# Second attention of a two-layer tower: class-key scores with the keys as weights and 64 queries moving in four column tiles

### What does this kernel compute?

```python
def _L1_attn_ref(x, Wq, bq, Wk, bk, Wv, bv, Wo, bo):
    q = (x @ Wq.T + bq).reshape(b, s, NHEADS, DK)
    k = (x @ Wk.T + bk).reshape(b, s, NHEADS, DK)
    v = (x @ Wv.T + bv).reshape(b, s, NHEADS, DV)
    w = jnp.einsum('bshd,bzhd->bhsz', q, k)
    w = w / jnp.sqrt(jnp.float32(DV))
    w = jax.nn.softmax(w, axis=-1)
    vw = jnp.einsum('bhsz,bzhd->bshd', w, v)
    vw = vw.reshape(b, s, NHEADS * DV)
    out = vw @ Wo.T + bo
    return out
```

### What does the change do?

The class-key scores are computed the other way round. Before, for each group and half of the queries, 128 queries (128 rows x 128) were the weights and 4 columns of the key, one for each head, moved: 128 matmuls, queries on the partitions of the result. Now the class keys of one sequence and set are the weights, 128 rows x 32 columns of which 4 are not zero, at a place that depends on `te`; 64 queries (two runs of 32) move, and the four sets accumulate into the same 32 rows. Four column tiles, one for each 32 of the 128 queries, write to four quarters of the partitions; again 128 matmuls. Their results have heads on partitions, and VectorE turns the bank of 512 columns in 32x32 blocks into `a_nsc`, which takes the place of the negation. The sign goes into the key block, which four operations with a factor of -1 write in place of one; GpSimd clears that block, now eight times as large, beforehand.

```diff
--- before.py
+++ after.py
@@ -288,8 +288,8 @@
             self.a_qc = sb(second, "a_qc", [P, 4, NB, 32])
             self.a_kc = sb(second, "a_kc", [P, 4, NB, 32])
             self.a_vc32 = sb(second, "a_vc32", [P, NB, 4, 32])
-            self.a_kblk = sb(second, "a_kblk", [P, 4, NB, 4])
-            self.a_nsc = sb(second, "a_nsc", [P, 256])
+            self.a_kblk = sb(second, "a_kblk", [P, 4, NB, 32])
+            self.a_nsc = sb(second, "a_nsc", [P, 2 * NB, 32])
             self.a_vc = sb(second, "a_vc", [P, 2, D])
             self.a_ec = sb(second, "a_ec", [P, 2, 256])
             self.a_pcq = sb(second, "a_pcq", [P, 2, T])
@@ -768,7 +768,7 @@
             own.did(e.memset(self.a_v_all[:, :, :, 272:288], 0.0))
             own.did(e.memset(self.a_nm[:], 0.0))
             if L == 1:
-                for m in (self.a_qc, self.a_kc, self.a_vc32):
+                for m in (self.a_qc, self.a_kc, self.a_vc32, self.a_kblk):
                     own.did(e.memset(m[:], 0.0))
             own.wait()
             if L == 1:
@@ -909,12 +909,11 @@
 
                 images_ready(e, NB - 1)
                 e.wait_ge(S["cls_kept"], 1)
-                for n in range(GROUPS):
-                    b, te = divmod(n, 4)
-                    for i in range(QT):
-                        at = 8 * n + 4 * i
-                        m = e.matmul(SB[3][:, at:at + 4], a_q[:, te, b * 256 + 128 * i:b * 256 + 128 * i + P], self.a_kblk[:, te, b],
-                                     start=True, stop=True)
+                for b in range(NB):
+                    for te in range(4):
+                        here = a_q[:, te, b * 256:b * 256 + 256].rearrange("p (i j x) -> p j i x", i=QT, j=4)
+                        for j in range(4):
+                            m = e.matmul(SB[3][ROWS[j], 64 * b:64 * b + 64], self.a_kblk[:, te, b], here[:, j], start=te == 0, stop=te == 3)
                 m.then_inc(S["cls_scores"], 1)
 
             def far_ends(bank, width):
@@ -1219,11 +1218,13 @@
                                         heads[:, te].unsqueeze(1).to_broadcast([P, NB, 16]), ALU.mult)
                     kcls = a_k[:, :, CLS:CLS + NB]
                     e.tensor_copy(self.a_kc[:, :, :, 0], kcls)
-                    e.tensor_tensor(self.a_kblk[:], kcls.unsqueeze(3).to_broadcast([P, 4, NB, 4]),
-                                    self.const("rowof").unsqueeze(1).unsqueeze(1).to_broadcast([P, 4, NB, 4]), ALU.mult).then_inc(S["cls_kept"], 1)
+                    for te in range(4):
+                        m = e.scalar_tensor_tensor(self.a_kblk[:, te, :, 4 * te:4 * te + 4], kcls[:, te].unsqueeze(2).to_broadcast([P, NB, 4]), -1.0,
+                                                   self.const("rowof").unsqueeze(1).to_broadcast([P, NB, 4]), ALU.mult, ALU.mult)
+                    m.then_inc(S["cls_kept"], 1)
             if full:
                 e.wait_ge(S["cls_scores"], 1)
-                e.tensor_scalar(self.a_nsc[:], SB[3][:, 0:256], -1.0, None, ALU.mult).then_inc(S["negated"], 1)
+                e.transpose(self.a_nsc[:].rearrange("p n c -> p (n c)"), SB[3]).then_inc(S["negated"], 1)
                 e.wait_ge(S["negated"], 1)
 
             def maximum(n):
@@ -1240,7 +1241,7 @@
                 e.wait_ge(S["max"], MAXIMA * n + MAXIMA)
                 if full:
                     nm = self.a_nm[:, s, :, 0:4]
-                    first = self.a_nsc[:, 8 * n:8 * n + 8].rearrange("p (i r) -> p i r", r=4)
+                    first = self.a_nsc[:, 2 * (n // 4):2 * (n // 4) + 2, 4 * (n % 4):4 * (n % 4) + 4]
                     e.tensor_tensor(nm, nm, first, ALU.min).then_inc(S["negated"], 1)
                     e.wait_ge(S["negated"], n + 2)
                 if n >= 4:
```

### What did one profiled run look like?

The page is one execution under the profiler, slowest core; times in us unless marked ns, Lnnn a source line. Parts: engine busy times, 40 slices in busy tenths (PEclk is TensorE's granted clock), DMA queues, the critical chain, the costliest instruction groups (busy, mean ns, idle before and its releaser), DMA issues.

```text
span 1637.9 us, 30266 instructions
## 1 busy us (share of the span) xinstructions
PE 1283.5 (78%) x10957; PEld 1058.0 (65%) x10957; DVE 872.8 (53%) x2113; ACT 493.0 (30%) x929; POOL 656.4 (40%) x624
## 2 busy tenths in 40 slices
PE   0043978888549999999999997898998737889960
PEld 0042965556338998998988986894555526778960
DVE  6688556662664333333333356626884465545552
ACT  0001445552323222222232222314553033334420
POOL 3873311233335555646650133400333116463534
PEclk9985989999779999999999998778999868999985
DMA  6332000111224232333330112000111103344423
GB/s 196 83 73 70 2 1 17 31 36 38 78 82 141 84 113 92 112 90 116 112 97 14 36 46 72 2 1 3 32 44 30 28 23 119 115 149 137 142 62 113
DMA packets 67175, 115.96 MB, mean 71 GB/s; under 512 B 14240, under 2 KB 48156, under 8 KB 66652
## 3 DMA queue, kind: packets, MB, share of 16 engines
q0 software_dynamic: 21248, 62.74, 12.5%
q1 hardware_dynamic: 45340, 48.14, 9.8%
q10 hardware_dynamic: 448, 3.15, 0.9%
HBM read 80.62 MB, written 26.81 MB: 66 GB/s over the span
## 4 chain that ended last, share of the span: by engine, by line
PE 68%; DVE 11%; POOL 7%; DMA 5%; issue 4%; ACT 3%; SPq 1%; DVEq 0%; POOLq 0%; ACTq 0%
PE psAll L1572 23%; PE psAll L1600 14%; PE psAll L902 4%; PE psAll L937 4%; PE psAll L1586 4%; PE psAll L957 4%; PE psAll L993 4%; PE psAll L1018 3%; DVE s_p L497 2%; POOL rows_in L1668 2%; POOL n_rows L1716 2%; PE psAll L916 1%; PE psAll L952 1%; PE psAll L896 1%; ACT a_e L1107 1%
## 5 line engine op out<-in xcount | busy, mean ns | idle before, releaser
L1572 PE MATMUL psAll<-w_hi,e_x 128*128 x800 | 268.7, 401 | 10.2 <-issue 10.2
L1600 PE MATMUL psAll<-w_hi,e_hl 128*128 (+1 forms) x1368 | 270.2, 287 | 2.7 <-issue 1.6
L1600 PEld LDWEIGHTS psAll<-w_hi,e_hl 128*128 128x128 f32 x1368 | 222.0, 192 | 5.4 <-issue 3.3
L1600 PE MATMUL psAll<-w_lo,e_hl 128*128 (+1 forms) x684 | 194.0, 284 | 0.0
L1572 PEld LDWEIGHTS psAll<-w_hi,e_x 128*128 128x128 f32 x800 | 151.1, 189 | 39.9 <-issue 10.9
L1748 DVE TENSOR_TENSOR e_h<-e_act,psAll 128x512 f32<-128x512 f32 x114 | 78.3, 687 | 180.0 <-PE psAll L1572 172.4
L1107 ACT ACTIVATE a_e<-psAll 128x512 f32<-128x512 f32 x256 | 138.8, 604 | 111.4 <-PE psAll L957 111.3
L1572 PE MATMUL psAll<-w_lo,e_x 128*128 x400 | 156.9, 392 | 0.0
L1698 POOL TENSOR_TENSOR w_lo<-w_stage,w_hi 128x1024 fp32r<-128x1024 f32 x64 | 153.1, 2393 | 5.4
L1636 ACT ACTIVATE e_hl<-psAll 128x512 fp32r<-128x512 f32 x171 | 96.2, 596 | 172.8 <-PE psAll L1586 170.8
L1600 PEld LDWEIGHTS psAll<-w_lo,e_hl 128*128 128x128 f32 x684 | 131.6, 192 | 2.2
(11 more groups left out here) (251 smaller groups left out, 2374.1 us busy)
## 6 DMA issues: line engine op xcount, KB each, us to landing
w_stage<-in_ffn POOLq DMA_DIRECT2D x64, 512.0 KB, 4.1
e_rows<-rows_in SPq DMA_DIRECT2D x80, 128.0 KB, 3.2
rows_out<-e_y SPq DMA_DIRECT2D x80, 128.0 KB, 2.2
a_R<-inv_dram POOLq DMA_DIRECT2D x64, 128.0 KB, 2.7
w_stage<-in_ffn SPq DMA_DIRECT2D x16, 512.0 KB, 4.0
rows_in<-s_zero SPq DMA_DIRECT2D x1, 5120.0 KB, 18.4
a_q<-a_mt SPq DMA_DIRECT2D x256, 1.0 KB
s_c<-in_s_c SPq DMA_DIRECT2D x4, 512.0 KB, 8.6
```

The lines of the kernel that those rows point to most:

```text
L1572: m = e.matmul(psS[:, bank, :], x(z, dt), w_of(a, PW * j + (PW // DT) * dt + 512 * c, 512), start=k == 0, stop=k == 2 * DT + 1)
L1600: m = e.matmul(psY[:, 0, 0:D], self.e_hl[:, z, at], w_of(a, O2 + D * (4 * c + f), D), start=c == 0 and f == 0 and k == 0, stop=c == HALVES ...
```

### How fast was the old version?

| | |
|---|---|
| median of 3 runs | 1640.82 us (1639.61 to 1642.02) |
| the profiled execution, its own time | 1639.73 us |
| its span in the trace | 1637.9 us |
| TensorE busy, matmuls | 1283.5 us, 78% of the span |
| TensorE busy, weight loads | 1058.0 us, 65% |
| VectorE busy | 872.8 us, 53% |
| ScalarE busy | 493.0 us, 30% |
| GpSimd busy | 656.4 us, 40% |
| mean granted TensorE clock | 0.911 of full speed |

### Faster or slower?

Faster: a run takes 1.2% less time than it did.

The changed kernel takes 1622.14 us (median of 4 runs, 1614.23 to 1624.76) against 1640.67 us before: a ratio of 0.988, 95% interval 0.9857 to 0.9902, or 18.5 us (1.2%) less. The profiled execution took 1624.76 us, its span is 1623.0 us and its mean granted clock 0.915.

A forecast was written before the change was run, and what follows sets the result against it. TensorE alone was taken to set the end in the class-key stretch: 20.8 us gained there, about 20.5 net of the longer turn, plus 1.5 for the clock, giving 1618.8 us, 1615 to 1623 eight times in ten.

The forecast's parts named there:

- That nothing ran beside the stretch: Class-key matmuls, 23.77 us between last value evacuation and VectorE's negation: TensorE alone there, so what they lose the end loses.
- The stretch's new length: Class-key matmuls on TensorE: 128 at the S4 stage's 23 ns apiece take about 3 us, a gain of 20.8 us.
- The turn over a bank of 512 columns: VectorE step before the first scores: 512 columns rather than 256 make it about 0.25 us longer.
- The larger clear: GpSimd's larger clear lies under the projections, where TensorE never stops; no time counted for it.
- What a higher clock would save in the first groups: Three groups of scores and first turned ones, some 3 to 4 us shorter if the clock holds; counted at 1.5 us.
- The forecast's rival: Class-key column tiles run one after another, some 0.2 us a matmul; time stays near 1641 us; chance of the same 0.03.

### Why was the prediction right?

The forecast was 1618.8 us, with 1615 to 1623 us as its range; 1622.14 us was measured. The path is the one forecast: the class-key scores stood alone on TensorE between the last value evacuation and the first scores, and that interval shrank from 24.33 to 6.00 us, which is the main cause of the 18.5 us by which the time fell. Of what made the stretch shorter the forecast named one half, the four column tiles; the other half is the clock, which fell inside the old stretch and does not fall in the new one.

Where the gain came from, measured step by step in the class-key stretch:

| form of the class-key scores | class-key stretch, us | granted clock | whole kernel, us |
|---|---|---|---|
| queries as weights, 4 columns move (before) | 23.8 | falls from 1.00 to 0.50 | 1640.67 |
| queries as weights, 32 columns move | 23.6 | falls from 1.00 to 0.50 | 1641.63 |
| queries as weights, 128 columns move | 14.6 | 1.00 | 1630.63 |
| keys as weights, 64 queries move, all on one column tile | 14.5 | 1.00 | 1630.1 |
| the same on four tiles, one tile after the other | 8.5 | 1.00 | 1624.92 |
| the same on four tiles, in turn (the change) | 5.2 | 1.00 | 1622.14 |
| no class-key matmuls | 0 | - | 1618.52 |

The rows come from three sessions, in which the kernel before took 1640.67 us (the change), 1639.43 us (128 columns) and 1640.26 us (the others).

So the gain has two halves of about equal size. Some 9.2 us come from the clock, which doesn't fall in the new form, and 9.3 us from spreading the work over four tiles in turn. Turning the roles of weights and moving operand brings next to nothing by itself at the full clock (14.6 us with 128 columns moving against 14.5); it is what makes room for the tiles. The Trainium skill, TensorEngine Tiling (Array Packing), section Performance Considerations, names this very swap: where 32 columns move, swap the roles and tile the columns in four. Its section Theoretical Speedup gives up to 4 times for a dimension of at most 32; here the stretch on one tile against four is 14.49 against 5.16 us, 2.8 times, or 3.6 times (14.49/4.07) if the 1.07 us gap in issue is left out. The trace agrees in kind and stays short of the figure.

The forecast priced the new stretch by the state-space stage, whose matmuls have the same form: 1024 records busy 23.3 us, 23 ns each. That mean mixes stretches of different granted clock. Two blocks of 128 records of that stage in the trace of before (length, busy us and count of PE, PEld, DVE, ACT, POOL, then granted clock, DMA share, GB/s):

```profile
111.91:113.91 2.00, 2.00 (x128) 1.84 (x128) 2.00 (x2) 0.00 (x0) 2.00 (x2) 1.00 0.00 0
119.70:123.35 3.65, 3.64 (x128) 3.40 (x128) 3.65 (x10) 0.00 (x0) 0.97 (x1) 0.50 0.02 4
```

At 1.00 a record cost 16 ns there (2.00/128), at 0.50 it cost 28 ns (3.64/128). One block does not fit: the stage's first, beside DMA engines that were busy for 0.98 of the time, took 3.43 us although its window reads a granted clock of 1.00; why is open.

Point by point:

- That nothing ran beside the stretch, so that what it loses the end loses: right. With the matmuls left out, the turn followed the last evacuation after 0.13 us and the kernel took 1618.52 us.
- The stretch's new length, forecast at 3 us as 128 matmuls at 23 ns: this term was mis-sized; it is 5.18 us. Two errors in it partly cancel, which was luck. The first is the count. The trace shows two records for an fp32 matmul, so the old 128 records were 64 matmuls of the program, and the new 128 matmuls are 256 records; 23 ns was the price of a record. With the right count it gives 5.8 us. The second is the price: at the full clock, where the new stretch ran, a record costs 16 ns by the row above, and the 256 records were busy 4.07 us, 16 ns each. The rest is the gap of 1.07 us in which TensorE waited for nothing that the profile shows; a forecast from busy time leaves such gaps out. A gap of that kind stands in the state-space stage too, after its first 221 records, 2.87 us before and 1.66 us after. What it is was not settled: it did not appear in the class-key stretch at 57 and 33 ns a record (one tile; one tile after the other), and whether instructions reached TensorE late was not tested.
- The turn over a bank of 512 columns, forecast at 0.25 us more than the negation: right, 0.73 against 0.44 us. The larger clear, placed under the projections by the forecast, ran before them, at 1017.9 us, but cost nothing: GpSimd idled for 6.27 us soon behind it.
- What a higher clock would save in the first groups, counted at 1.5 us: about right for the first ones, less over all. From the first scores to the first exponentials it is 14.5 us before (1103.57 to 1118.09) and 12.9 after (1087.49 to 1100.36), 1.65 us less; over all groups 0.8 us stay (155.5 us from the first scores to the class queries before, 154.7 after). The first scores ran at 1.00, 1.22 us in place of 2.17, but the third took 2.09 us as before. The clock fell among the first groups in every form in which it still stood at 1.00 when they began, and with no class-key matmul at all it fell between the first and the second scores, where TensorE waits for maxima. The long stretch of before was thus not needed for it to fall there.
- What the forecast missed: it took the old price as a price of the form and the clock only as a bonus behind it. The trace of before, cut finely, already held both prices inside the stretch itself: 0.109 us a record at 1.00 and 0.211 us at 0.50.
- The sum: the stretch's 5.18 us in place of 3.0 and the 0.8 us in place of 1.5 make 2.9 of the 3.5 us by which the forecast gain of 22.0 us is above the measured 18.5; the rest is within the spread of the runs.

The forecast's rival, that the column tiles would run one after another at some 0.2 us a matmul and the time stay near 1641 us, would have been wrong even in its own case: with all the work on one tile the stretch took 14.49 us, 0.057 us a record, and the kernel 1630.1 us. The clock stayed at 1.00 there.

Not settled: executions of the changed kernel spread from 1614.2 to 1624.8 us, and the profiled one was already 2.25 us late when the changed stretch began and lost 2.0 us more behind the class queries, in code that the change doesn't touch. No run here looked for the cause.

### What carries over to other kernels?

A stretch in which TensorE is busy throughout and nothing runs beside it is worth as much as its length. Cut it finely and read the granted clock in it: the old form paid 9.2 of its 23.8 us for a clock that fell inside it. Where few columns move against 128x128 weights, try to make the few columns the weights and to spread the moving side over four column tiles, with neighbours in the order on different tiles: here 23.8 us became 5.2, and the order was worth 3.3 us of the stretch. Before multiplying a price read from records, compare the count of records with the loops of the program, and the granted clock where the price was read with that where it will be paid.

### What was not expected of the hardware?

- The clock fell from 1.00 to 0.50 in a stretch in which matmuls and weight loads were busy without a pause by the records (4.00 of 4.00 us in the window in which it fell); with 32 columns moving it fell as with 4, with 128 it stayed at 1.00, and 32 times the columns took 14.6 us where the few took 23.8. Why is open.
- The order of the same instructions over four column tiles changed the cost of a record from 33 ns (one tile after the other) to 16 ns busy, or 20 ns with the gap in issue (in turn).
